# Identity transposes at the heads of two graph attentions, and an earlier first turn of the output projection, in a fused GNN and expert-attention kernel

### Which function is being tuned?

```python
def gat_conv(x, edge_index, W, a_src, a_dst, bias, heads, out_ch, concat):
    ei = _add_self_loops(edge_index, n)
    src, dst = (ei[0], ei[1])
    xl = (x @ W).reshape(n, heads, out_ch)
    alpha_src = einsum('nhc,hc->nh', xl, a_src); alpha_dst = einsum('nhc,hc->nh', xl, a_dst)
    e = leaky_relu(alpha_src[src] + alpha_dst[dst], 0.2)
    e = exp(e - segment_max(e, dst)[dst])
    alpha = e / (segment_sum(e, dst)[dst] + 1e-16)
    out = segment_sum(xl[src] * alpha[:, :, None], dst)
    return out + bias

def gnn(x, ...):                      # 1250 nodes, 40000 edges, 768 columns
    h = relu(layer_norm(gat_conv(x, 4 heads of 256))) + (x @ Wr1 + br1)
    return layer_norm(gat_conv(h, 1 head of 768)) + (h @ Wr2 + br2)

x = x + gnn(layernorm(x))
x = x + experts(layernorm(x))         # gate picks 2 of 3 experts; each a causal attention
                                      # with head dim 256; then combined @ Wp + bp
```

### What was edited?

Head of attention 1: after the last projected tokens are moved, TensorE makes 48 transposes of the identity into PSUM bank 0, which nothing reads, and turns the lowest scores of heads 0 and 1. After it spreads the levels of head 0 it makes 14 more, spreads the levels of head 1 (before: ahead of unit 3), and makes 6 more. VectorE computes the levels of head 1 before the first scores (before: at step 1), the second pair of PSUM banks for spread levels is (5, 4) instead of (4, 7), and the places of the turns, masks and reductions of heads 2 and 3 are one or two steps earlier. Head of attention 2: TensorE makes 24 transposes of the identity first. Output projection: the transposes of block 0 of the result stand in TensorE's program before the last weighted average of the last expert, and its high and low parts before the last store and the last scaling (before: after them).

```diff
-    ROWS_OF_1, TURN_2, TURN_3, TURN_ALL = 3, 4, 6, 9
-    LEVELS_OF_1, MASK_3, REDUCE_2, REDUCE_3 = 1, 3, 6, 8
+    TURN_2, TURN_3, TURN_ALL = 2, 5, 9
+    KEEP_1, MASK_3, REDUCE_2, REDUCE_3, KEEP_ALL = 1, 2, 5, 8, 11
...
-        first_level = [[banks[:, i * BANK:(i + 1) * BANK] for i in of] for of in ((3, 7), (4, 7))]
+        first_level = [[banks[:, i * BANK:(i + 1) * BANK] for i in of] for of in ((3, 7), (5, 4))]
...
             mask_last(dve, 2)
             reduce_lowest(dve, 1)
+            levels_of(dve, 1, 2, link, first_ready)
             for n in range(AHEAD):
                 score(n)
             for t in range(UNITS + INVERT):
-                if t == LEVELS_OF_1:
-                    levels_of(dve, 1, 2, link, first_ready)
...
-                if t == ROWS_OF_1:
+                if t == KEEP_1:
                     keep_level(1)
-                if t == TURN_ALL:
+                if t == KEEP_ALL:
                     act.wait_ge(all_turned, 1)
...
                 for k in (1, 0):
-                    if r and k:
-
-                        pe.wait_ge(first_level_ready, 1)
...
+            def stay_at_work(times):
+
+                for _ in range(times):
+                    pe.transpose(banks[:, 0:P], ident[:, :], ident[:, :])
+
+            pe.wait_ge(first_low_moved, NB)
+            stay_at_work(48)
             turn_lowest(pe, 0)
             turn_lowest(pe, 1)
             spread_level(0)
+            stay_at_work(14)
+            spread_level(1)
+            stay_at_work(6)
             for n in range(UNITS):
                 r, s, w, head, first, wide = of_unit(n)
-                if n == ROWS_OF_1:
-                    spread_level(1)
...
                 if n == TURN_ALL:
                     pe.wait_ge(first_ready, 6)
+
+                    pe.wait_ge(first_level_ready, 1)
...
     @block.tensor
     def _(pe):
+
+        for _ in range(24):
+            pe.transpose(banks[:, 0:P], ident[:, :], ident[:, :])
         for n in range(UNITS):
...
             if e + 1 < EXPERTS:
                 project(e + 1, 0)
+            else:
+
+                pe.wait_ge(a_free, EXPERTS * (NB + CT) + 1)
+                out_transposes(pe, 0)
             average(e, NB - 1)
...
             high_prob(NB - 1)
+            if e == EXPERTS - 1:
+                out_high(act, 0)
             store(e, NB - 2)
...
             low_prob(NB - 1)
             if e + 1 < EXPERTS:
                 set_edges(e + 1)
+            else:
+                out_low(dve, 0)
             take(NB - 1)
...
-        pe.wait_ge(a_free, EXPERTS * (NB + CT) + 1)
-        transposes(0)
         thirds.wait(pe, EXPERTS - 1)
         for b in range(NB):
             if b + 1 < NB:
-                transposes(b + 1)
+                out_transposes(pe, b + 1)
             products(b)
```

More of the change, by code:

```diff
@@ L782, in prepare @@
         stored_all = ((skip_out, 16 * NB), (stored, 16 * NB))
-    return xl_0, mask_last, turn_lowest, reduce_lowest, levels_of, low_turned, skipped, stored_all
+    return xl_0, mask_last, turn_lowest, reduce_lowest, levels_of, low_turned, skipped, xT_moved, stored_all
 def attend_and_project(nc, sem, banks, block, prepared, table, table_2, table_in, weights, w2, xl_rows, src_col, level_cols,
@@ L820, in attend_and_project @@
     MASKS_LAST = range(6, NB - 1)
-    xl_0, mask_last, turn_lowest, reduce_lowest, levels_of, lowest_turned, projected, stored_all = prepared
-    ROWS_OF_1, TURN_2, TURN_3, TURN_ALL = 3, 4, 6, 9
-    LEVELS_OF_1, MASK_3, REDUCE_2, REDUCE_3 = 1, 3, 6, 8
+    xl_0, mask_last, turn_lowest, reduce_lowest, levels_of, lowest_turned, projected, first_low_moved, stored_all = prepared
+    TURN_2, TURN_3, TURN_ALL = 2, 5, 9
+    KEEP_1, MASK_3, REDUCE_2, REDUCE_3, KEEP_ALL = 1, 2, 5, 8, 11
     with ExitStack() as ctx:
@@ L1943, in run_experts, with out_transposes, out_high, out_low @@
     y_out = [sem(f"y_out_x{u}") for u in (0, 1)]
+    bias_row, yt, yT, xt, out_t = (places[n] for n in ("bias_row", "yt", "yT", "xt", "out_t"))
+    ps_t, ps_o = banks[:, 0:2 * BANK], [banks[:, i * BANK:(i + 2) * BANK] for i in (4, 6)]
+    (bias_in, out_turned, high_moved, moved, product, out_taken, out_ready) = (
+        sem(n + "_o") for n in ("bias_in", "out_turned", "high_moved", "moved", "product", "out_taken", "out_ready"))
+    yt_in, xt_in, out_left = ([sem(f"{n}_o{u}") for u in (0, 1)] for n in ("yt_in", "xt_in", "out_left"))
+    def out_transposes(pe, b):
+        pe.wait_ge(yt_in[b % 2], 16 * (b // 2 + 1))
+        if b:
+            pe.wait_ge(moved, b)
+        for k in range(KT):
+            last = pe.transpose(ps_t[:, k * P:(k + 1) * P], yt[b % 2][:, k * P:(k + 1) * P], ident[:, :])
+        last.then_inc(out_turned, 1)
+    def out_high(act, b):
+        act.wait_ge(out_turned, b + 1)
+        if b >= 2:
+            act.wait_ge(product, b - 1)
+        act.activation(yT[b % 2][0][:, :, :], ps_t[:, 0:C_IN].rearrange("p (k c) -> p k c", k=KT), ACT.Copy
+                       ).then_inc(high_moved, 1)
+    def out_low(dve, b):
+        dve.wait_ge(high_moved, b + 1)
+        dve.tensor_tensor(yT[b % 2][1][:, :, :], ps_t[:, 0:C_IN].rearrange("p (k c) -> p k c", k=KT),
+                          yT[b % 2][0][:, :, :], ALU.subtract).then_inc(moved, 1)
     @block.sync
@@ L2343, in _ @@
     def _(pe):
[L2344 to L2350, removed]
         def products(b):
@@ L2376, in _ @@
     def _(act):
[L2377 to L2382, removed]
+        for b in range(1, NB):
+            out_high(act, b)
     @block.vector
     def _(dve):
[L2386 to L2389, removed]
         def close(b):
@@ L2400, in _ @@
         dve.wait_ge(bias_in, 16)
-        low_part(0)
         for b in range(NB):
             if b + 1 < NB:
-                low_part(b + 1)
+                out_low(dve, b + 1)
             close(b)
```

### What did one profiled run look like?

The page is one execution under the profiler, slowest core; times in us unless marked ns, Lnnn a source line. Parts: engine busy times, 40 slices in busy tenths (PEclk is TensorE's granted clock), DMA queues, the critical chain, the costliest instruction groups (busy, mean ns, idle before and its releaser), DMA issues. The chain is left out here.

```text
span 1232.7 us, 17601 instructions
## 1 busy us (share of the span) xinstructions
PE 1153.1 (94%) x6542; PEld 978.5 (79%) x6542; DVE 858.0 (70%) x1801; ACT 499.5 (41%) x914; POOL 188.1 (15%) x262
## 2 busy tenths in 40 slices
PE   2799999996999999999997999899999999999897
PEld 1466666775888888888886888789888988898897
DVE  7988887988899988767667699755533553364233
ACT  4778885332464465110044355432332242224110
POOL 4643442200000000000001133220210030003000
PEclk9999999997999999999998999999999999999899
DMA  7111120241641124122236122220120011003143
GB/s 252 43 48 64 48 78 23 89 175 60 228 142 60 43 56 142 68 77 70 90 109 241 35 78 73 74 98 1 48 69 6 9 48 64 1 14 111 62 165 117
DMA packets 51922, 101.06 MB, mean 82 GB/s; under 512 B 6440, under 2 KB 27020, under 8 KB 51838
## 3 DMA queue, kind: packets, MB, share of 16 engines
q1 hardware_dynamic: 46990, 94.84, 22.7%
q10 hardware_dynamic: 4608, 4.98, 1.2%
q0 software_dynamic: 240, 0.12, 0.1%
HBM read 70.36 MB, written 29.57 MB: 81 GB/s over the span
## 5 line engine op out<-in xcount | busy, mean ns | idle before, releaser
L1184 PE MATMUL banks<-xl,weight_m 128*128 128x257 f32 x800 | 179.4, 385 | 4.6 <-DVE weight_m L1024 4.4
L1184 PEld LDWEIGHTS banks<-xl,weight_m 128*128 128x128 f32 x800 | 152.5, 192 | 29.9 <-DVE weight_m L1024 8.1
L1789 PE MATMUL banks_x<-xl,part_high 128*128 128x512 f32 (+1 forms) x400 | 101.8, 346 | 5.5 <-DVE part_low L1603 5.3
L1077 ACT ACTIVATE weight_m<-weight_m,src_col 128x512 f32<-128x512 f32 (+1 forms) x120 | 76.5, 649 | 63.2 <-DVE weight_m L1015 63.1
L727 PE MATMUL banks<-weight_high,xT 128*128 128x512 f32 x240 | 88.2, 421 | 0.0
L727 PE MATMUL banks<-skips_high,xT 128*128 128x512 f32 x240 | 88.2, 417 | 0.0
L1364 PE MATMUL banks<-skips_m,xT_m 128*128 128x512 f32 (+1 forms) x480 | 85.1, 336 | 0.0
L446 DVE TENSOR_SCALAR key_hot<-key_ids,key 128x360 bf16<-128x360 f16 x316 | 83.3, 325 | 0.3 <-DVE key L532 0.3
L1789 PEld LDWEIGHTS banks_x<-xl,part_high 128*128 128x128 f32 x400 | 70.0, 193 | 15.6 <-DVE part_low L1603 6.2
L1364 PEld LDWEIGHTS banks<-skips_m,xT_m 128*128 128x128 f32 x480 | 74.4, 190 | 9.4
L1364 PE MATMUL banks<-weight_high,xT_m 128*128 128x512 f32 (+1 forms) x320 | 81.0, 340 | 0.0
(11 more groups left out here) (293 smaller groups left out, 2510.9 us busy)
## 6 DMA issues: line engine op xcount, KB each, us to landing
xl_rows<-xl_t SPq DMA_DIRECT2D x10, 514.0 KB, 3.5
xl<-xl_rows SPq DMA_DIRECT2D x4, 1285.0 KB, 6.9
skip<-out_p SPq DMA_DIRECT2D x10, 512.0 KB, 2.9
skip_t_m<-skip SPq DMA_DIRECT2D x10, 512.0 KB, 3.3
w_raw<-in_L_ffn_Wqk SPq DMA_DIRECT2D x6, 768.0 KB, 5.6
xt<-in_x SPq DMA_DIRECT2D x10, 384.0 KB, 3.9
out_m<-in_x SPq DMA_DIRECT2D x10, 384.0 KB, 3.1
skip<-out_m SPq DMA_DIRECT2D x10, 384.0 KB, 2.3
```

The lines of the kernel that those rows point to most:

```text
L1077: act.activation(weight[n % WEIGHTS][:, 0:wide], weight[n % WEIGHTS][:, 0:wide], ACT.Exp, bias=src_col[:, s, head, 1:2]).then_inc(exp_read ...
L1184: last = pe.matmul(sums[r % 2][:, k, 0:HID + 1], weight[n % WEIGHTS][:, k * P:(k + 1) * P], xl[:, head, s, :] if r else xl_0[:, s, :], sta ...
L1789: last = pe.matmul(sums[r % 2][:, k, bank, 0:columns], of[:, k * P:(k + 1) * P], to[:, s, at:at + columns], start=(s == 0 and i == 0), sto ...
```

### How long did it take before?

| | before |
|---|---|
| median of 3 runs, us | 1234.01 (1232.58 to 1234.38) |
| time of the profiled execution, us | 1234.48 |
| span of its profile, us | 1232.7 |
| mean granted TensorE clock | 0.984 of full |
| TensorE busy | 1153.1 us, 94% |
| VectorE busy | 858.0 us, 70% |
| ScalarE busy | 499.5 us, 41% |
| GpSimd busy | 188.1 us, 15% |

### What happened to the run time?

The kernel now needs 0.72% less time.

The changed kernel takes 1224.65 us (median of 7 runs, 1223.65 to 1226.99) against 1233.8 us before (7 runs beside them): ratio 0.9928, 95% interval 0.9917 to 0.9938, or 9 us less. The profiled execution has a span of 1222.8 us against 1232.7.

What follows compares the result with a forecast made beforehand. TensorE was taken to bound nearly all of the span, waiting and falling to half clock at three places. Gains of 4.2, 1.8, 4.8 and 1.2 us sum to 12.0, less 0.5 for reopened waits: 1222.5 us, in 1218.5 to 1228.5.

Steps and rivals of the forecast that it cites:

- Head of attention 1: Wait for the lowest scores: full clock 2.8 us, head 1's levels 1.04, earlier VectorE reduction some 0.4; together 4.2 us.
- Head of attention 2: First 5.54 us of products run at 0.50 clock, worth 2.7 us at full; 1.8 us counted.
- The doubt: Attention 2: the block opens only some 2.7 us before its first product, so 24 transposes barely fit and the clock may fall.
- Start of the output projection: Block 0's turn and both parts move into the wait ahead of the last average; block 0 ends 4.8 us earlier.
- The 1.2: Last average: if the earlier turn holds the clock, up to half of 6.49 us is saved; at four in ten, 1.2 us.
- what reopens behind: After the three places: 0.5 us taken off for waits that reopen, as TensorE stays the limit between them.
- The way to a slower kernel: Both attention heads: clock falls despite the transposes, 0.22 us each, costing 6 us against the output projection's 4.8: 1236 us.

### Why was the prediction right, and which of its terms was too small?

The forecast was 1222.5 us, in 1218.5 to 1228.5; 1224.65 was measured, 0.72% less than before. It was right in direction and size because TensorE sets the time nearly everywhere, so what is won at its three waits travels on to the end. The places of the change brought 12.8 us where 12.0 were forecast, and 2.8 us were lost behind them where 0.5 was allowed.

**Main cause.** TensorE waited at three places: for the lowest scores at the head of attention 1, for the first weights at the head of attention 2, and ahead of the last weighted average, behind which the output projection starts. Its granted clock fell to 0.50 (1.2 GHz), and it then was the limit at half speed. The change shortens or fills these waits. By the trace, 4.6 us came from the head of attention 1, 2.2 us from that of attention 2 and 6.0 us from the output projection's start, 12.8 in all; 2.8 us were lost again in the tail, which is the output projection from the end of block 0's products to the last product. Left out alone, the 92 identity transposes brought the half clock back at both heads (0.50 and 0.74 where the changed kernel has 1.00), and the stretch from the first turn of lowest scores to attention 2 grew by 3.7 us. Three kernels without the change at attention 1 took 378.30 to 379.38 us for that stretch, four with the transposes 374.28 to 375.44. The kernel before with the early turn of block 0 alone took 1226.85 us against 1233.62.

**Head of attention 1: forecast 4.2 us, measured 4.6.** The split was said to be 2.8 for the clock, 1.0 for spreading the levels of head 1 over the partitions in the wait instead of between the units, and 0.4 for the earlier reduction. Without the transposes 0.9 us of the gain was left, in keeping with the 1.0, though equal programs differ by up to 1.2 us over this stretch. The first reduction began right behind VectorE's last mask, at 288.25 instead of 289.19 us, and the first product 0.38 us earlier.

**Head of attention 2: forecast 1.8 us, measured 2.2 by the end of that stage and the experts.** The doubt was whether the clock falls in spite of 24 transposes. They ran in 2.81 us from 658.46, up to the first product at 661.19, and the first 240 products took 42.46 us instead of 45.10: 2.6 won, 0.5 of it given back before the last average. The doubt was a sound one: in two other kernels with the same 24 transposes the clock fell while they ran, and they took 4.06 and 4.48 us. The stretch up to the first product was then about 1 us longer than in the changed kernel (375.22 and 375.44 against 374.29), and the products behind ran at 0.91 of the clock or more. So the 1.8 us lies between what these executions gave: 2.2 in one, about 1 in the others.

**Start of the output projection: forecast 4.8 us and 1.2 by chance, measured 6.0.** The turn (the transposes) of block 0 and its split into high and low parts ran in the wait ahead of the last average, and the next products followed it after one turn of 0.66 us. The 1.2 was a chance of four in ten on up to 3 us, and the profiled execution shows a part of it: the average took 5.35 us, not 6.49, which is 1.1 of the 6.0; the turn's own share is 4.9. Over the kernels that were traced, with the turn early the average took 3.86 us at full clock in three and 5.3 in two; with the turn late it took 6.49, 5.22 and 6.26. That the early turn makes the shorter average likelier is not shown by so few. A kernel does not fix the clock by itself: the seven runs of the changed kernel had a mean granted clock of 0.988 to 0.997. The Trainium skill, "TensorE: Matmul & The Clock Gate", section "What's actually happening", says that the monitor behind the clock runs free of the kernel's start, so that the point of change differs between executions; the spread of the clock over these seven runs agrees.

**The step that was mis-sized: what reopens behind.** It was put at 0.5 us as a general allowance; it measured 2.8. The reasoning held that TensorE stays the limit between the places of the change. In the output projection that is true only by a margin: the load of a block of the combined result (a y load) is issued 2.9 us after the products of an earlier block end (two steps of VectorE, the store's issue, the issue of the load of the input x), and its data are wanted one block, 7.1 us, after that end, which leaves 4.2 us, just what the load takes. The chain of before had two such loads in it at 4.21 and 4.27 us, a sign that was there to be read. In the changed kernel they took 4.91, 5.16 and 5.40 us, since a piece of TensorE's code was fetched during or right ahead of each.

**Why the loads slowed.** Not from the changed code near them: the early turn alone left the tail at 64.41 us. The 92 added matmuls and their 92 weight loads move the boundaries between TensorE's pieces of code, each of which comes as one packet of 0.02 MB. 36 more transposes in an early idle stretch, which make it 256 instructions with the 184 of the change, moved the packets out of the loads and took the kernel to 1221.08 us, with a tail of 64.66 us; 92 transposes put into the same early stretch of the kernel before moved them in and made it slower, 1238.56 us against 1234.56, with a tail of 67.17 us instead of 64.54. Issuing each y load one block earlier took the waits away whatever the code does: 1220.21 us. That the place of the code decides is shown by these two kernels; that the code packet is what slows the load rests on the traces, in which every slow load of the chain has one with it. The same 2.6 us explain why leaving the transposes out cost only 2.1 us by the medians, though it lost about 5 us at the two heads: it also freed the tail (64.79 us).

**The way to a slower kernel did not come.** It needed the clock to fall before or during the filling transposes, at both attention heads. At attention 1, 48 of them ran in 5.40 us from 279.66, directly behind the last product and at full clock, and were over at 285.06, 1.84 us before the turn. At attention 2 it is what happened in the two kernels with 4.06 and 4.48 us for the 24, at a cost of about 1 us, and not in the changed kernel's profiled execution.

**What stays open.** 1.4 of the 4.0 us by which 92 early transposes slowed the kernel before are not in the profiled execution. Whether the code packet delays a load by sharing one of its DMA engines, or in another way, was not tried; the issue of 1.70 us instead of 0.40, where packet and issue fell together, says that at least a part can lie in the issue. Each kernel was traced once, so the clock's share in a difference of medians is not known.

### What carries over to other kernels?

Where the limiting engine is TensorE and it waits a few microseconds, price the wait twice: its length, and the half-clock stretch behind it; work moved from behind the wait into it pays both, and transposes of a constant pay only the second. When instructions are added anywhere, look at late loads that land just in time: a fixed slack equal to a load's median time is a wait that any shift can open. Here, issuing the load one block earlier ended it and cost nothing.

### What did the runs show of the hardware that was not expected?

The fetch of an engine's own code is seen in data transfers. One packet of 0.02 MB on the instruction queue, among the 422 packets (1.15 MB) that the load of 384 KB, the store and the x load ahead of it moved in that time, went with landings of 5.16 and 5.40 us (changed kernel) and 5.24 and 5.18 us (kernel before with 92 transposes at the start), against 4.21 and 4.27 us without it (kernel before); the longest landing without a packet in any chain was 4.47 us. Where the packet began within 0.1 us of the load's issue, the issue took 1.70 us (changed kernel) and 1.68 us (kernel before with 92 transposes) instead of 0.40, and the landing 4.91 and 4.90. Its place follows the count of TensorE's instructions ahead of it: 184 more moved it into the loads, 256 more left it outside them. The fills also show a limit: 24 transposes behind 2.59 us without work took 2.81 us at full clock in two kernels and 4.06 and 4.48 us in two others, so a fill that starts behind a wait holds the clock in some executions and not in others. The Trainium skill, "Runtime: NRT & Kernel Launch", section "Instruction fetch mechanics", calls the cost of crossing a boundary between blocks of code "mostly hidden"; for the sequencer the traces agree, as TensorE's products kept their 6.48 us per block, but for loads with no slack the measured 1 us each, 2.6 us in this kernel's tail, stands against it.
